# Fill work ahead of a half's first product in the opening, and matmuls without a reader in the last step of the second attention

### Which function is being tuned?

```python
mod = (_silu(L0_c) @ L0_wmod).reshape(L0_c.shape[0], 6, 1, -1)
h = _layernorm(x, axis=-1) * (1 + ca) + sa          # sa, ca: parts of mod
q = _rmsnorm(h @ wq_a.T, q_a_ln_w) @ wq_b.T         # layer 0: wq_a, wkv_a are one product here
ckv_kpe = h @ wkv_a.T
...
q = (x @ wq).reshape(B, T, N_HEADS, HEAD_DIM)       # layer 1
k = x @ wk
v = x @ wv
scores = jnp.einsum('bqhd,bkd->bhqk', q, k) * scale
scores = jnp.where(causal[None, None], scores, -jnp.inf)
probs = jax.nn.softmax(scores.astype(jnp.float32), axis=-1).astype(x.dtype)
out = jnp.einsum('bhqk,bkd->bqhd', probs, v).reshape(B, T, C)
```

### Which lines change?

In the opening, the items of `FILL` are given to tiles by a list of their own. In halves 1, 2 and 3 the items of the first tile are issued after the transposes of the first two tiles and ahead of the first tile's product, and `vo` has two items there instead of one, so that the last tile has none. In the last step of the second attention, TensorE issues two matmuls of 256 columns into a maxima bank at each place where two maxima units stood in the other steps, 24 places in all; nothing reads them.

```diff
-FILL = [[("lat",)], [("vo", g) for g in range(4)], [("vo", g) for g in range(4, 8)], [("rows", 0, 1), ("cols", 0, 1), ("rows", 0, 2), ("g",)]]
+FILL = [[[("lat",)], [], [], []], [[("vo", 0), ("vo", 1)], [("vo", 2)], [("vo", 3)], []], [[("vo", 4), ("vo", 5)], [("vo", 6)], [("vo", 7)], []],
+        [[("rows", 0, 1)], [("cols", 0, 1)], [("rows", 0, 2)], [("g",)]]]
...
                         if i + 1 < TH:
                             normed(first + i + 1)
+                        ahead = g > 0 and i == 0
+                        for what in work[i] if ahead else ():
+                            fill(what)
                         products(first + i)
-                        for what in work[i:i + 1]:
+                        for what in () if ahead else work[i]:
                             fill(what)
...
+                def unread(t):
+                    tile = mxp[0]
+                    for jj in range(2):
+                        rows = slice(RG * jj, RG * jj + MAXROW)
+                        nc.tensor.matmul(tile[:, jj, 0:2 * P], q[t % SLOTS1][rows, 0, 0:P], k.keys[rows, t // NG, 0:2 * P], start=True, stop=True)
+
...
                     for i in range(MQUAD):
                         for u in mine[i:i + 1]:
                             maximum(u)
+                        if t == STEPS1 - 1:
+                            if n == 0 and i == 0:
+                                pe.wait_ge(s["mx_done"], MSTEP * STEPS1)
+                                pe.wait_ge(s["mrow_done"], STEPS1)
+                            unread(t)
                         for j in range(2 * i, min(2 * i + 2, UNITS1_OF[n])):
                             score(t, n, j)
```

More of the change, by code:

```diff
@@ L80 @@
 WBANKS = 2
-FILL = [[("lat",)], [("vo", g) for g in range(4)], [("vo", g) for g in range(4, 8)], [("rows", 0, 1), ("cols", 0, 1), ("rows", 0, 2), ("g",)]]
+FILL = [[[("lat",)], [], [], []], [[("vo", 0), ("vo", 1)], [("vo", 2)], [("vo", 3)], []], [[("vo", 4), ("vo", 5)], [("vo", 6)], [("vo", 7)], []],
+        [[("rows", 0, 1)], [("cols", 0, 1)], [("rows", 0, 2)], [("g",)]]]
 TAIL = [("d", c) for c in range(C)] + [("rows", 1, 2), ("rows", 1, 0), ("cols", 1, 0), ("rows", 1, 1), ("cols", 1, 1)]
-WPLACES = [("rows", 0, 0), ("cols", 0, 0)] + [place for what in sum(FILL, []) + TAIL
+WPLACES = [("rows", 0, 0), ("cols", 0, 0)] + [place for what in sum(sum(FILL, []), []) + TAIL
                                               for place in ([("lat", 0), ("lat", 1)] if what == ("lat",) else [what])]
@@ L434, in half @@
                             squares(first)
-                        for what in work[i:i + 1]:
+                        for what in work[i]:
                             copied(what)
```

### What does the profiler show before the change?

How to read it: one execution, slowest core, us unless ns; L and a number is a source line. 1 busy time by engine, 2 the same in 40 slices (tenths; PEclk the granted TensorE clock), 3 DMA queues, 4 the chain that set the end, 5 groups by cost and what they waited for, 6 DMA issues and landing times. The chain is left out here.

```text
span 2147.5 us, 34578 instructions
## 1 busy us (share of the span) xinstructions
PE 1968.2 (92%) x12776; PEld 1173.9 (55%) x12776; DVE 1174.7 (55%) x2557; ACT 903.5 (42%) x1909; POOL 524.4 (24%) x408
## 2 busy tenths in 40 slices
PE   5859999999999999999977899997999999999698
PEld 4535666666666666666643454554444444444277
DVE  3546655555555555555402455446676776675078
ACT  3413344444444444444430122221666656666344
POOL 0014235555434443555330000000000000000143
PEclk9869999999999999999998999995999999999599
DMA  9752233222233323322235221144132132220121
GB/s 310 258 155 60 61 80 81 70 58 57 69 81 80 80 71 80 80 67 59 56 107 189 66 67 48 58 113 125 22 53 47 33 53 45 35 38 18 33 87 59
DMA packets 113594, 172.21 MB, mean 80 GB/s; under 512 B 26186, under 2 KB 46826, under 8 KB 113298
## 3 DMA queue, kind: packets, MB, share of 16 engines
q1 hardware_dynamic: 112402, 169.75, 29.9%
q10 hardware_dynamic: 1024, 0.26, 0.1%
HBM read 84.32 MB, written 29.38 MB: 53 GB/s over the span
## 5 line engine op out<-in xcount | busy, mean ns | idle before, releaser
L886 ACT ACTIVATE at_prob<-at_scp 128x512 f32<-128x512 f32 (+1 forms) x608 | 349.7, 576 | 512.2 <-PE at_scp L989 511.0
L1659 ACT ACTIVATE as_prob<-as_scp 128x512 f32<-128x512 f32 (+2 forms) x640 | 309.0, 563 | 200.3 <-PE as_scp L1769 148.9
L921 DVE CUSTOM_DVE_ANT_0 at_junk<-at_mxp,causal 128x128 f32<-128x128 f32 (+3 forms) x512 | 243.4, 488 | 188.6 <-PE at_mxp L1000 183.9
L1709 DVE TENSOR_REDUCE as_mxd<-as_mxp 128x2 f32<-128x256 f32 (+3 forms) x256 | 202.6, 820 | 98.3 <-PE as_mxp L1788 96.1
L916 DVE TENSOR_REDUCE at_mxf<-at_mxp 128x1 f32<-128x512 f32 x256 | 175.9, 687 | 141.3 <-PE at_mxp L1000 137.4
L1694 POOL TENSOR_TENSOR l_att_t<-l_att_t,as_spread 64x1024 f32<-64x1024 f32 x16 | 37.9, 2367 | 863.2 <-DMA as_spread<-l_recips 863.2
L1707 DVE TENSOR_REDUCE as_mxf<-as_mxp 128x2 f32<-128x1024 f32 x128 | 151.0, 1221 | 52.8 <-PE as_mxp L1783 52.6
L816 POOL TENSOR_TENSOR at_pre<-at_prob 128x512 f32<-128x512 f32 x64 | 80.1, 1281 | 407.2 <-ACT at_prob L886 407.2
L816 POOL TENSOR_TENSOR at_pre<-at_pre,at_prob 128x512 f32<-128x512 f32 x128 | 160.3, 1282 | 3.6 <-ACT at_prob L886 1.2
L1807 PE MATMUL as_op<-as_prob,l_vn 128*32 128x512 f32 (+3 forms) x1536 | 160.4, 540 | 0.0
L1022 PE MATMUL at_op<-at_prob,l_cn 128*32 128x512 f32 (+3 forms) x1536 | 143.7, 491 | 4.0 <-ACT at_u_sb L857 4.0
(11 more groups left out here) (248 smaller groups left out, 3480.5 us busy)
## 6 DMA issues: line engine op xcount, KB each, us to landing
hd_late_q<-at_slo SPq DMA_DIRECT2D x96, 128.0 KB, 2.4
at_qhi<-at_shi SPq DMA_DIRECT2D x96, 128.0 KB, 2.4
at_qlo<-at_slo SPq DMA_DIRECT2D x96, 128.0 KB, 2.5
hd_early_q<-at_shi SPq DMA_DIRECT2D x84, 128.0 KB, 2.5
at_spread<-l_recips SPq DMA_DIRECT2D x64, 128.0 KB, 2.7
l_o<-at_u_sb SPq DMA_DIRECT2D x16, 512.0 KB, 3.3
hd_early<-in_wmod SPq DMA_DIRECT2D x7, 1024.0 KB, 7.4
hd_late<-l_o SPq DMA_DIRECT2D x12, 512.0 KB, 4.1
```

The costliest lines, as they stand in the source:

```text
L886: nc.scalar.activation(prob[:, x % RING0, c0:HALF], scp[x % BANKS0][:, c0:HALF], ACT.Exp).then_inc(s["exp_done"], 1)
L921: nc.vector.tensor_tensor_reduce(out=junk[:, u % 2, 0:w], in0=tile[:, 0:w], in1=k.causal[:, HALF - w:HALF], scale=1.0, scalar=LOWEST, op0= ...
L1659: nc.scalar.activation(prob[:, x % RING1, cols], scp[x % BANKS1][:, cols], ACT.Exp).then_inc(s["exp_done"], 1)
L1709: nc.vector.reduce_max(mxd[:, t % 2, :, i, qt:qt + 1], tile[:, :, 0:(qt % 4 + 1) * P], AX_X).then_inc(s["mx_done"], 1)
```

### How fast was the old version?

| what | value |
|---|---|
| time, median of 3 (lowest to highest) | 2156.2 us (2155.67 to 2158.36) |
| the profiled execution: its time | 2149.3 us |
| the profiled execution: its span | 2147.5 us |
| TensorE matmul busy | 1968.2 us (92%) |
| ScalarE busy | 903.5 us (42%) |
| VectorE busy | 1174.7 us (55%) |

### What was expected?

The prediction took TensorE to bound both the opening and the last step, and summed 2156.2 - 3.7 - 4.5 = 2148.0 us, between 2141.0 and 2156.0; faster by over 0.2% with 0.72, within 0.2% with 0.18, slower with 0.10.

### Did it help?

Change in run time: -0.49%.

The changed kernel takes 2145.9 us (2144.15 to 2148.23, five executions), the kernel before 2156.2 us (2155.49 to 2158.36). The ratio is 0.9951, with a 95% interval of 0.9937 to 0.9966: a gain of 10.6 us by the ratio, between 7.3 and 13.6 (the medians differ by 10.3).

What follows compares the result with a forecast made beforehand.

Steps and rivals of the forecast that it cites:

- The opening wins 3 to 4 us: Opening, halves two to four: the new order should gain 3 to 4 us, and the layer behind waits for its end.
- The single figures: Opening: about 2.1 us won in the third half, 3 in the last, about 2 us later in the second.
- The third half drops about 2.1 us: Opening, third half: two `vo` items, 1.06 us each, fit into TensorE's 4.03 us idle time, leaving the stretch behind.
- the fourth about 3: Opening, last half: modulation rows, 3.22 us, move into idle time and leave about 3 us less behind it.
- The second half pays about 2 us: Opening, second half: first `vo` waits for a bank VectorE frees at 46.1 to 47.5 us; product about 2 us later.
- The added matmuls hold the clock at 2.4 GHz: Last step, first eight quads: if the clock holds, 25.80 us falls to about 20.6 us or a little less.
- The last four quads pay up to 1 us: Last step, last four quads: partly at full clock already, they pay up to 1 us, 0.22 us a pair.
- The strongest way to the other side: Last step: clock stays at 1.2 GHz, 24 pairs cost 10.6 us, kernel about 2163 us; slower given 0.10.
- the opening's term (3.7): Opening: the 3.7 us subtracted from 2156.2 us for the new order of fill work.
- the last step's (4.5): Last step without maxima: about 4.5 us of gain from the added matmuls, doubted in part because they are half as wide.

### Why was the prediction right in its total, and where its steps missed?

The main cause of the 10.6 us gained is two shorter stretches on TensorE, and the traces show each apart; they hold 7.3 us of it. The first is the opening, which takes the rows in four halves. The new order shortened its second to fourth half together from between 59.2 and 59.5 us (three traces) to between 54.9 and 55.6 us (four traces), about 4.2 us on the means; alone it gained 5.4 us of the kernel's time (3.7 to 7.3). The second is the last step of the second attention, 12 quads of scores and values (a quad is a half of the queries with a tile of keys). The added matmuls shortened it from 45.26 to 42.20 us, 3.06 us, and all four traces with these matmuls lie within 0.08 us; alone they gained 1.7 us of the kernel's time, in an interval that reaches zero. The sum of the stretches, 7.3 us, is the lower end of the measured interval of 7.3 to 13.6; where the other 3 us lie no trace shows.

- *The opening wins 3 to 4 us, and the layer behind waits for its end.* Confirmed, and a little low: the traces show 4.2 us. With this part alone the kernel took 2149.46 us instead of 2155.73. The single figures (2.1 and 3 us won, 2 us paid) add up to 3.1 us, while the sum took 3.7; the steps below show where the rest came from.
- *The third half drops about 2.1 us, two weight products (`vo`) moved into idle time, and the fourth about 3, a modulation row moved.* The third was undersized: it went from 20.2 to 16.8 us on the means (17.66 twice, 15.98 and 15.99). The two `vo` items had taken 1.94 and 1.06 us, the first of them behind a product at the lower clock, and with them in the idle time that product itself ran at a better clock (1.78 to 2.77 us, where it had been 3.36). The fourth gave 2.5 us: its item had taken 3.1 to 3.2 us, partly at the lower clock, and takes 1.95 us in its new place.
- *The second half pays about 2 us, since its fill work waits for a PSUM bank that VectorE frees.* Confirmed: TensorE stands idle 6.18 us until VectorE is done, where the old order waited 4.3 for ScalarE. The half takes 20.6 to 22.1 us, and 19.5 to 20.3 in the old order, 1.5 us on the means. With the second half alone put back to the old order, the second to fourth half took 52.34 us together, 2.5 to 3.3 us less, and the kernel 2144.05 us.
- *The added matmuls hold the clock at 2.4 GHz, and the first eight quads of the last step fall from 25.8 to about 20.6 us.* This step failed. The granted clock was 1.00 of full speed in the first four quads (quads 0 to 3) and 0.66 in the next four (quads 4 to 7), and the eight took 22.27 us (8.94 + 13.33). With matmuls of twice the width the clock in quads 4 to 7 was 0.64: more of the same does not hold it there. What raises or lowers it in those quads was not found.
- *The last four quads pay up to 1 us for their added matmuls.* They paid 0.46 us (12.02 to 12.48).
- *The strongest way to the other side, a clock that stays at 1.2 GHz in the last step, so that the added matmuls only cost.* It came about for a part of the step only: 0.66 in quads 4 to 7, where the stretch still shrank by 0.75 us.
- *2148.0 us in all, 8.2 us of gain.* The time measured was 2145.9. Against the traces the opening's term (3.7) was 0.5 us short and the last step's (4.5) 1.4 us too large. That the two errors partly offset each other is luck, since the larger term rested on a clock that did not hold. The remaining 3 us of the measured gain are not in the two stretches. They may be scatter or an effect of the order on the clock elsewhere; that stays open. Executions differ by 9 us in stretches that no change touched.

The first pair of traces, 1.1 us apart, would have told a reader that nothing had happened. It set an execution of before with the clock at 1.00 over 24 us early in the first attention (the stage took 1007.94 us) beside one of after with 0.79 over the same 24 us (1011.86 us). A second trace of the unchanged kernel had 0.86 there and 1012.02 us, so the loss was not the change's doing.

On the clock's fall: before the change it fell in the first four quads of the last step (0.62 there) although TensorE was busy 11.27 of 11.72 us, and no wait on it in the 10 us up to the fall was longer than 0.39 us:

```profile
1979.87 0.38 PE L1766 MATMUL as_scp<-as_q,l_keys 49*128 49x256 f32 x1 [0.39 <-ACT as_prob L1659]
```

The Trainium skill, "TensorE: Matmul & The Clock Gate", section "A second HAM failure mode: psum-queue depth-cycling", tells of a kernel whose clock goes back and forth because TensorE idles briefly and often between groups of matmuls. The traces agree only as far as short waits and a falling clock stand side by side; that the waits are the cause, no run here shows. The first eight quads of the step before speak against short waits as the whole cause: there the clock was 1.00, though TensorE was busy for only 19.10 of 20.64 us and the longest wait was 0.6 us, as the list of its waits has it (us in total, times, longest).

```profile
PE as_mxp L1783 <- DVE as_mxf L1707: 0.8, 2, 0.6
PE as_scp L1766 <- ACT as_prob L1659: 0.6, 2, 0.3
```

### What carries over to other kernels?

Fill work belongs ahead of a product that waits for another engine only where its own inputs and banks are free by then: two halves gained 2.5 and 3.4 us, and the one whose bank came late lost 1.5. A stretch that has lost work can be slower than the full one when its clock is lower: eight quads without maxima took 25.80 us at clock 0.56, and with them 20.64 us at 1.00. So compare the granted clock of both before calling a stretch cheap. Matmuls that nobody reads moved the fall of the clock here, from the first four quads to the next four, and did not end it. For changes below half a per cent, cut several traces at the same instructions, and judge a change by the stretches that it touches.

### What did the runs show of the hardware that was not expected?

- The last step repeats to 0.01 us over three traces without the added matmuls (45.26, 45.26, 45.25) and to 0.08 us over four with them (42.12 to 42.20). The clock repeats too: over its three groups of four quads it was 0.62, 0.50 and 0.82 in both traces of the unchanged kernel, and 1.00, 0.66 and 0.82 in three traces with the added matmuls.
- A busy TensorE was no sign of a full clock: in quads 4 to 7 of the unchanged kernel it was busy 13.25 of 14.08 us, and the clock was 0.50 throughout.
- In the first attention the clock does not repeat: its mean over the same 24 us was 1.00 in one execution of the unchanged kernel and 0.86 in another, and the stage took 1007.94 and 1012.02 us.
- Matmuls of twice the width left the clock of quads 4 to 7 at 0.64 and raised that of the last four quads from 0.82 to 0.99.
